# Output projection of a 16-head cross attention moved from a stage of its own into the loop over head pairs

**Trace summary.** The page is one execution under the profiler, slowest core; times in us unless marked ns, Lnnn a source line. Parts: engine busy times, 40 slices in busy tenths (PEclk is TensorE's granted clock), DMA queues, the critical chain, the costliest instruction groups (busy, mean ns, idle before and its releaser), DMA issues. The chain is left out here.

```text
span 2416.5 us, 37994 instructions
## 1 busy us (share of the span) xinstructions
PE 2304.9 (95%) x12683; PEld 1239.7 (51%) x12683; DVE 1802.8 (75%) x3165; ACT 1550.3 (64%) x2182; POOL 1026.2 (42%) x901
## 2 busy tenths in 40 slices
PE   5899798989999999999999999999999999999996
PEld 2688696545444444444444444444444444444445
DVE  7788614777887888787878888888788878876663
ACT  0377334757776777677767777777677677765551
POOL 5100011005454445454455454545445545557880
PEclk8899899979999999999999999999999999999997
DMA  1000114520000000000000000000000000000002
GB/s 69 0 1 1 55 43 152 216 103 14 14 14 16 23 18 12 17 24 14 14 17 23 19 12 19 23 14 16 14 23 19 12 24 18 14 16 27 18 7 87
DMA packets 81755, 75.04 MB, mean 31 GB/s; under 512 B 4856, under 2 KB 65048, under 8 KB 81184
## 3 DMA queue, kind: packets, MB, share of 16 engines
q1 hardware_dynamic: 81568, 72.67, 9.2%
HBM read 41.71 MB, written 30.95 MB: 30 GB/s over the span
## 5 line engine op out<-in xcount | busy, mean ns | idle before, releaser
L1282 POOL TENSOR_TENSOR den<-den,p_ring 128x416 f32<-128x416 f32 (+1 forms) x800 | 949.3, 1190 | 825.2 <-ACT p_ring L1443 825.2
L1443 ACT ACTIVATE p_ring<-banks_d 128x1024 f32<-128x1024 f32 (+1 forms) x816 | 827.7, 1022 | 145.2 <-PE banks_d L1303 112.8
L1551 DVE TENSOR_TENSOR den<-den,p_ring 128x608 f32<-128x608 f32 (+1 forms) x800 | 824.6, 1041 | 39.4 <-ACT p_ring L1443 35.0
L1317 PE MATMUL banks_d<-p_ring,v 128*64 128x512 f32 (+1 forms) x3264 | 827.1, 610 | 0.0
L1527 DVE CUSTOM_DVE_ANT_0 rise<-banks_d,rise 128x512 f32<-128x512 f32 x672 | 462.3, 688 | 244.2 <-PE banks_d L1340 240.7
L1453 ACT ACTIVATE rise<-banks_d 128x512 f32<-128x512 f32 x672 | 401.4, 597 | 232.1 <-PE banks_d L1340 231.4
L1303 PE MATMUL banks_d<-q,kk 64*128 64x512 f32 x3264 | 533.4, 402 | 0.0
L1303 PEld LDWEIGHTS banks_d<-q,kk 64*128 64x128 f32 x3264 | 300.0, 186 | 99.8 <-ACT p_ring L1443 29.2
L1317 PEld LDWEIGHTS banks_d<-p_ring,v 128*64 128x64 f32 (+1 forms) x3264 | 182.8, 135 | 320.4 <-issue 238.6
L1303 PE MATMUL banks_d<-q,kl 64*128 64x512 f32 x1632 | 327.2, 391 | 0.0
L1340 PE MATMUL banks_d<-ahead,q 64*128 64x512 f32 x1344 | 305.9, 444 | 6.4 <-DVE q L1540 3.0
(11 more groups left out here) (251 smaller groups left out, 2224.0 us busy)
## 6 DMA issues: line engine op xcount, KB each, us to landing
v_scratch<-v_stage SPq DMA_DIRECT2D x100, 256.0 KB, 2.0
v<-v_scratch SPq DMA_DIRECT2D x96, 256.0 KB
o_scratch<-o_raw SPq DMA_DIRECT2D x8, 512.0 KB, 4.1
o_all<-o_scratch SPq DMA_DIRECT2D x8, 512.0 KB, 7.4
up<-in_c_fc SPq DMA_DIRECT2D x8, 256.0 KB, 2.8
down<-in_c_proj SPq DMA_DIRECT2D x8, 256.0 KB, 3.2
ctxT<-in_ctxT SPq DMA_DIRECT2D x1, 1602.0 KB, 11.8
ctxT<-in_ctxT SPq DMA_DIRECT2D x1, 1600.0 KB, 8.3
```

Source lines behind the costliest of these rows:

```text
L1282: pool.tensor_tensor(acc, acc, new, ALU.add).then_inc(den_pool, 1)
L1317: last = pe.matmul(o_banks[rows, h, :], v[0:keys, ci % VRING, t % 4, rows], p_ring[0:keys, G % RING, head * BANK:(head + 1) * BANK], start ...
L1443: act.activation(p_ring[0:keys, G % RING, :].rearrange("p (b n) -> p b n", b=2), s_banks[0:keys, 2 * h:2 * h + 2, :], ACT.Exp, scale=scale ...
L1551: dve.tensor_tensor(acc, acc, new, ALU.add).then_inc(den_vector, 1)
```

**Old kernel.**

- time, median of 3: 2415.89 us (2414.97 to 2420.35)
- profiled execution, its own time: 2418.18 us
- span in the trace: 2416.5 us
- mean granted TensorE clock: 0.971
- TensorE matmul busy: 2304.9 us (95%)
- VectorE busy: 1802.8 us (75%)
- ScalarE busy: 1550.3 us (64%)
- GpSimd busy: 1026.2 us (42%)

**Computes.**

```python
def _L1_xattn_ref(x, context, ln_gamma, ln_beta, w_q, w_kv, w_out, b_out, gate):
    NUM_HEADS, DIM_HEAD, INNER, SCALE = 16, 64, 1024, 64 ** -0.5
    ...
    xn = _layernorm(x, ln_gamma, ln_beta)
    q = (xn @ w_q).reshape(B, SQ, NUM_HEADS, DIM_HEAD)
    kv = context @ w_kv
    ...
    scores = jnp.einsum('bqhd,bkhd->bhqk', q * SCALE, k)
    attn = jax.nn.softmax(scores, axis=-1)
    out = jnp.einsum('bhqk,bkhd->bqhd', attn, v).reshape(B, SQ, INNER)
    out = out @ w_out + b_out
    return out * jnp.tanh(gate[0])

def _ternary(w):                     # in the last feed-forward, for W1 and W2
    scale = jnp.maximum(jnp.mean(jnp.abs(w)), 1e-08)
    w_t = jnp.clip(jnp.round(w / scale), -1.0, 1.0)
    return w + jax.lax.stop_gradient(w_t - w)
...
x = x + _L0_xattn_ref(...)           # one head of 128
x = x + _L0_ffn_ref(...)             # eight experts, top two
x = x + _L1_xattn_ref(_layernorm(x), ctx_1024, ...)
x = x + _L1_ffn_ref(_layernorm(x), ...)
```

**Change tried.** After the sums of a pair are made (tile 1 of the next pair), ScalarE copies them over a part of `den` that is free by then, and at tile 5 TensorE transposes them, so that each query's sum stands on its partition; VectorE inverts 16 columns and multiplies them by tanh(gate). At tiles 9 and 17 TensorE multiplies the unscaled output of one query half by the rows of `w_out`, head by head (16 products of 64 x 128 by 64 x 128 in all a pair); ScalarE copies each 128 x 1024 result to SBUF, and VectorE adds it to x in eight operations of 128 columns, each with its own scale column. The spreading matmuls, the reciprocals over 128 x 512, the scaling of the heads, the DRAM tensor and `join_heads` go. The bias is added to x in the first pair, and the feed-forward's weights are quantised within the last pair. For the last pair itself these steps stand behind the loop.

```diff
         return "sums", p - 1
-    if i == 1 and b == 2 and p > 0:
-        return "spread", p - 1
+    if i == 1 and b == 1 and p > 0:
+        return "turn", p - 1
+    if i == 1 and b in (2, 4) and p > 0:
+        return "out", p - 1, b // 2 - 1
+    if i == 1 and b == 6 and not more:
+        return ("size",)
...
+        def totals(p):
+            return den[:, p % 2, 0, 0:BANK]
+        def y_part(p):
+            return den[:, p % 2, 1, :].rearrange("p (b n) -> p b n", b=2)
...
-                            pool.wait_ge(aux_full, full["sums", p - 2])
+                            pool.wait_ge(x_added, 2 * (p - 2) + 3)
...
-            def spread(p):
-                aux_free("spread", p)
-                pe.wait_ge(inverted, 4 * p + 4)
-                for h in range(HALVES):
-                    last = pe.matmul(aux[:, h, :], g.select[:, h, :], inverse[:, :], start=True, stop=True)
+            def turn_sums(p):
+                aux_free("turn", p)
+                for i in range(4):
+                    last = pe.transpose(aux[:, 0, i * P:(i + 1) * P], totals(p)[:, i * P:(i + 1) * P], g.ident[:, :])
                 last.then_inc(aux_full, 1)
 
+            def out_project(p, h):
+                aux_free("out", p, h)
+                pe.wait_ge(o_copied, 2 * p + 1 + h)
+                for i in range(4):
+                    for head in range(2):
+                        rows = slice(head * DH, (head + 1) * DH)
+                        last = pe.matmul(aux[:, head, i * P:(i + 1) * P], o_raw[rows, h, i * P:(i + 1) * P],
+                                         g.w_out[rows, p, :], start=True, stop=True)
+                last.then_inc(aux_full, 1)
+            def add_sizes():
+                aux_free("size")
+                pe.wait_ge(size_ready, 2)
+                pe.matmul(aux[:, 0, 0:2], g.ones[:, :], size[:, :], start=True, stop=True).then_inc(aux_full, 1)
+            pe.wait_ge(g.last_in, 16 * len(g.last_loads))
...
-                if h == 0 and p > 0:
-                    act.wait_ge(g.o_out, 16 * p)
                 act.activation(o_raw[:, h, :], o_banks[:, h, :], ACT.Copy).then_inc(o_copied, 1)
 
+            def keep_sums(p):
+                act.wait_ge(aux_full, full["sums", p])
+                act.activation(totals(p), aux[:, 0, :], ACT.Copy).then_inc(aux_act, 1)
+            def keep_out(p, h):
+                act.wait_ge(aux_full, full["out", p, h])
+                if p > 0 or h > 0:
+                    act.wait_ge(x_added, 2 * p + h + 1)
+                act.activation(y_part(p), aux, ACT.Copy).then_inc(aux_act, 1)
+            act.wait_ge(g.last_in, 16 * len(g.last_loads))
+            act.activation(g.gate[:, :], g.gate[:, :], ACT.Tanh).then_inc(gate_ready, 1)
...
+                    if work is not None and work[0] == "sums":
+                        keep_sums(p - 1)
+                    if work is not None and work[0] == "out":
+                        keep_out(p - 1, work[2])
+                    if p == PAIRS - 1 and t == 20:
+                        for i in range(2):
+                            act.activation(rise[:, i, :], g.w[:, i, :], ACT.Abs, accum_out=size[:, i:i + 1])\
+                                .then_inc(size_ready, 1)
...
+            keep_sums(PAIRS - 1)
+            for h in range(HALVES):
+                keep_out(PAIRS - 1, h)
...
-            def take_sums(p):
-                dve.wait_ge(aux_full, full["sums", p])
-                dve.tensor_copy(inverse[:, :], aux[:, 0, :]).then_inc(aux_dve, 1)
-                dve.wait_ge(aux_dve, after["sums", p][1])
-            def invert(part):
-                cols = inverse[:, part * P:(part + 1) * P]
-                dve.reciprocal(cols, cols).then_inc(inverted, 1)
-            def scale_output(p):
-                dve.wait_ge(aux_full, full["spread", p])
-                dve.wait_ge(o_copied, 2 * p + 2)
-                dve.tensor_tensor(o_raw[:, :, :], o_raw[:, :, :], aux, ALU.mult).then_inc(aux_dve, 1)
+            def invert(p):
+                dve.wait_ge(aux_full, full["turn", p])
+                dve.reciprocal(inverse[:, :, :], aux[:, 0, :].rearrange("p (i s k) -> p i s k", i=4, s=4)[:, :, :, 0])\
+                    .then_inc(aux_dve, 1)
+                dve.wait_ge(aux_dve, after["turn", p][1])
+                dve.tensor_scalar(inverse[:, :, :], inverse[:, :, :], g.gate[:, 0:1], None, ALU.mult).then_inc(inverted, 1)
+            def add_out(p, h):
+                dve.wait_ge(aux_act, after["out", p, h][0])
+                dve.wait_ge(inverted, p + 1)
+                for head in range(2):
+                    if head == 0:
+                        dve.wait_ge(x_added, 1 + 2 * p + h)
+                    else:
+                        dve.wait_ge(half_added, 2 + 2 * p + h)
+                    for i in range(4):
+                        x = g.x[:, 4 * h + i, :]
+                        last = dve.scalar_tensor_tensor(x, y_part(p)[:, head, i * P:(i + 1) * P],
+                                                        inverse[:, i, 2 * h + head:2 * h + head + 1], x, ALU.mult, ALU.add)
+                    last.then_inc(half_added if head == 0 else x_added, 1)
+            def add_bias():
+                dve.wait_ge(gate_ready, 1)
+                dve.tensor_scalar(g.b_out[:, :], g.b_out[:, :], g.gate[:, 0:1], None, ALU.mult).then_inc(half_added, 1)
+                dve.wait_ge(half_added, 1)
+                dve.tensor_tensor(g.x[:, :, :], g.x[:, :, :], g.b_out[:, :].unsqueeze(1).to_broadcast([P, QT, P]), ALU.add)\
+                    .then_inc(x_added, 1)
+            def ternary():
+                step = chain(dve, less_step)
+                dve.wait_ge(aux_full, full["size",])
+                dve.tensor_scalar(bound[:, 0, :], aux[:, 0, 0:2], 1.0 / (P * FF), 1e-8, ALU.mult, ALU.max).then_inc(aux_dve, 1)
+                dve.wait_ge(aux_dve, after["size",][1])
+                step(dve.tensor_scalar(bound[:, 0, :], bound[:, 0, :], 0.5, None, ALU.mult))
+                step(dve.tensor_scalar(bound[:, 1, :], bound[:, 0, :], -1.0, None, ALU.mult))
+                for i in range(2):
+                    step(dve.tensor_scalar(rise[:, i, :], g.w[:, i, :], bound[:, 1, i:i + 1], None, ALU.is_lt))
+                    step(dve.scalar_tensor_tensor(g.tern[:, i, :], g.w[:, i, :], bound[:, 0, i:i + 1], rise[:, i, :],
+                                                  ALU.is_gt, ALU.subtract))
+                    step(dve.tensor_tensor(g.tern[:, i, :], g.tern[:, i, :], g.w[:, i, :], ALU.subtract))
+                    step(dve.tensor_tensor(g.tern[:, i, :], g.tern[:, i, :], g.w[:, i, :], ALU.add))
...
-                        if work[0] == "sums":
-                            take_sums(p - 1)
-                        if work[0] == "spread":
-                            scale_output(p - 1)
+                        if work[0] == "turn":
+                            invert(p - 1)
+                        if work[0] == "out":
+                            add_out(p - 1, work[2])
+                        if work[0] == "size":
+                            ternary()
                         if work[0] == "q":
                             split_q(p + 2)
-                    if 2 <= t < 6 and p > 0:
-                        invert(t - 2)
-            take_sums(PAIRS - 1)
-            for part in range(4):
-                invert(part)
-            scale_output(PAIRS - 1)
-def join_heads(core, g):
...
+                    if p == 0 and t == 1:
+                        add_bias()
+            invert(PAIRS - 1)
+            for h in range(HALVES):
+                add_out(PAIRS - 1, h)
```

More of the change, by code:

```diff
@@ L838, in first_maxima @@
     g.ones_r = kept("ones_r", [P, P], F32R)
-    g.select = kept("select", [P, 2, P])
     g.v_out = [core.sem(f"v_out{i}") for i in range(V_STAGE)]
@@ L848, in first_maxima @@
         banks = core.psum("banks_m", [P, 8, BANK], ctx)
-        names = ("chained_m", "var_ready_m", "root_ready_m", "xn_ready_m", "turned_m", "xnT_ready_m", "pool_step_m",
+        names = ("chained_m", "var_ready_m", "root_ready_m", "xn_ready_m", "turned_m", "xnT_ready_m",
                  "q_full_m", "q_hi_ready_m", "q_low_ready_m", "kt_full", "kt_ready_m", "max_full_m", "max_act", "max_dve",
                  "v_full", "v_act", "v_dve", "ones_ready")
-        (chained, var_ready, root_ready, xn_ready, turned, xnT_ready, pool_step, q_full, q_hi_ready, q_low_ready,
+        (chained, var_ready, root_ready, xn_ready, turned, xnT_ready, q_full, q_hi_ready, q_low_ready,
          kt_full, kt_ready, max_full, max_act, max_dve, v_full, v_act, v_dve, ones_ready) = (core.sem(n) for n in names)
@@ L872, in _ @@
                 sp.wait_ge(g.v_out[i], 16 * len(range(i, units, V_STAGE)))
[L874 to L880, removed]
         @block.tensor
@@ L1182, in aux_order @@
             if work is not None:
-                event(work, **{"scalar" if work[0] == "last" else "vector": 1})
```

(52 more changed lines are left out.)

**Forecast.** TensorE's order, waiting for the shared PSUM banks, was taken to bound the loop, and a chain of single steps the end. Near 29 us lost against 21.5 saved gave about 7 us slower: 2423 us, range 2402 to 2438.

**Outcome.** Run time went up by 0.54%.

The changed kernel took 2430.12 us (median of 4, 2426.45 to 2431.74) against 2415.61 us (2414.97 to 2420.35) for the kernel before: 14.5 us slower, ratio 1.0054 with a 95% interval of 1.0036 to 1.0072.

The account below looks back on a forecast made before the run.

Parts of the forecast that it names:

- The end of the kernel: Behind the loop: a new chain of about 13 us replaces 34.8 us, so some 21 to 22 us go.
- The projections: Behind the loop: for each half 8 products at 0.27 us each, 2.1 us at most.
- the transposes: Behind the loop, in the new chain ahead of the inverse: about 1 us.
- TensorE's own work in the loop: Each of seven pairs loses 1.98 us of spreading, gains about 1 us transposes and 2 to 4 us products: about 2 us more.
- The piece of additions: In the loop: eight VectorE additions in one piece, 2.2 to 2.7 us, delay the next maximum; two a pair cost 1 to 1.5 us each.
- The last pair: Last pair of the loop, with the quantising: about 4 us longer.
- The sum: Whole kernel: near 29 us more in the loop against 21.5 us saved behind it, about 7 us slower.

**Why the prediction was right, and which of its terms were mis-sized.**

**The main cause.** The kernel got slower (2430.1 us against 2415.6 us) because in the traces the end gained 23.6 us and the loop lost 32.8 us. Most of the loop's loss, 3.3 us in each of six pairs or some 20 us, came from where VectorE's eight additions to x for each query half stand: in one piece of 2.32 us ahead of a running maximum that TensorE needs done before it may use the two shared PSUM banks again. With the additions left out of the first seven pairs the kernel took 2409.0 us beside 2419.0 us for the kernel before; with all additions made, but two at a time in places where VectorE was idle anyway, 2407.2 us beside 2418.5 us. So the same work, cut into pieces of two and put where VectorE idles, turns the change from 0.54% slower to 0.45% faster.

**The end of the kernel: right, a little small.** I put the new chain behind the loop at about 13 us against 34.8 us, 21 to 22 us saved; it took 11.2 us, 23.6 us saved. The projections were taken at up to 2.1 us for a half, from the old projection's 0.27 us a product, and took 1.16 us; the transposes took 0.66 us where I had 1. The 0.27 us was too dear a price for one reason more: the old projection began at half the clock. The stretches of the trace before (length, busy us of PE, PEld and VectorE with ScalarE and GpSimd idle, granted clock, DMA):

```profile
2368.07:2373.78 5.71, 5.71 (x27) 5.71 (x27) 4.57 (x5) 0.00 (x0) 0.00 (x0) 0.50 1.03 418
2373.78:2385.34 11.56, 11.55 (x103) 11.36 (x102) 0.00 (x0) 0.00 (x0) 0.00 (x0) 1.00 0.19 74
```

At the full clock it made 103 passes in 11.56 us, 0.11 us a pass, and a product is two passes. The new projection made its 16 passes in 1.16 us at a granted clock of 1.00, 0.07 us a pass. The Trainium skill's page "TensorEngine Tiling (Array Packing)", section "Tiling Modes", tells of products that use part of the rows running at the same time in one array; the trace agrees, with 0.07 us a pass of 64 rows against 0.11 us a pass of 128.

**TensorE's own work in the loop: mis-sized.** I forecast about 2 us more a pair: new transposes and products, less the spreading of the inverses over partitions that went. With products, copies and additions all left out of seven pairs the kernel took 2386.0 us, 2.9 us a pair less than with only the additions left out; and that kernel, which has the transposes but not the spreading, is 2.3 us a pair under the kernel before. The balance is +0.6 us: the two heads' products overlap (1.10 us a half, 2.2 us a pair, the lower end of my 2 to 4 us), and what the spreading had cost was more than its 1.98 us, since its result also held the banks for the scaling (0.40 us of wait) and the reciprocals delayed a maximum (0.18 us). With the transposes at 0.66 us these rows give 1.9 of the 2.3 us; the other 0.4 us are not traced.

**The piece of additions: mechanism and price right, the adding up too tight.** I gave each of two pieces 1 to 1.5 us of wait, with the wait for ScalarE's copy on top. TensorE waited 1.15 and 0.27 us for maxima after each, 1.42 us, and the additions cost 3.4 us a pair in all. But together with about 2 us of TensorE's own work these terms make 4 to 5 us a pair before the copy, and I wrote 4 to 4.5 us with it. A pair was 4.0 us longer only because the own work came to 0.6 us and not 2: two misses that cancel, which is luck in the number.

**The last pair: 5.0 us, forecast about 4.** 3.8 us of it are the quantising of the feed-forward's weights: 8.4 us of VectorE in one piece, behind which ScalarE waited 5.55 us and TensorE 1.70 us. About 1.6 us of the 3.8 (an estimate, from what such a stretch adds to other pairs) are TensorE's lower clock right behind that wait (granted 0.58 over 4 us), which I had not forecast. With the quantising moved behind the loop the last pair was 3.8 us shorter and showed no such stretch, but the end was 6.6 us longer, and the kernel's ratio was 1.0043 against 1.0054, no measurable difference. The other 1.2 us are what the projections, copies and transposes cost over the old spreading. This pair makes no maxima, and there the additions showed no cost: it took 195.1 us with them left out and 195.2 us with them made two at a time, in both runs with two stretches at the lower clock.

**The sum.** Forecast were 29 us in the loop against 21.5 us saved, 7 us slower. In the traces the loop grew by 32.8 us: about 27.4 us in the seven pairs without the steps of the clock, 4.8 us in such steps (five against two), 0.6 us ahead of the first copy. Less 23.6 us, and 0.9 us less behind them in the feed-forward, that makes the 8.3 us of the traces. So the traces come near the forecast in part by luck: the steps of the clock were no term of it, and without them the difference would be about 3.5 us. The medians differ by 14.5 us, twice the forecast. The traced run of the changed kernel was its fastest and that of the kernel before above its median, and only these runs can be looked into, so how the other 6.2 us lie is open. The clock may have a part in it: the traced run had a mean granted clock of 0.975, and the other three runs of the changed kernel, 2.2 to 5.3 us longer, 0.970.

**My explanation fell once on the way.** I had expected that spreading the additions, two at a time, over the ends of four tiles would bring 14 to 17 us; it brought nothing (2432.7 us, ratio 1.0058). A tile's end is no idle time of VectorE at two of these four tiles, and GpSimd's additions ran beside them, so that two additions took 1.50 us. With stand-ins of like length that read SBUF once, spreading to the same places did help: 2413.0 us spread, 2427.5 us in one piece. The places matter, then, and so does the longer time of the real additions there. The latter alone decides nothing: in the places where VectorE was idle anyway the mean addition still took 0.451 us instead of 0.347, and the kernel was as fast as with the additions left out (ratios 0.9955 and 0.9951). That the sharing of SBUF's read side with GpSimd is what lengthens them is the likely reason, not one that these runs set apart: the stand-ins also write one column where an addition writes 128.

**What to carry to other kernels.**

Where a buffer is handed back by an engine that works in order, new work on that engine costs by how late it makes the hand-back, not by its length: 4.6 us of additions a pair cost 3.4 us in one place and nothing measurable in another. Look in the timeline for the places where that engine waits for the one that binds, and put the work right ahead of those waits in pieces no longer than the wait; the busy share (75% for VectorE here, before and after) does not tell the two places apart. Spreading evenly is no substitute, above all when the pieces get longer beside another engine's work. And look at the granted clock before a price is taken from a row: the 0.27 us a product here came from a stretch whose first third ran at 0.50.

**What the runs showed of the hardware that I had not expected.**

A VectorE operation with two SBUF inputs lasted longer when GpSimd's ran beside it: one that began with a GpSimd operation of 1.08 us ended just after it, 1.24 us long. The mean of one addition went from 0.347 us in one piece to 0.616 us when spread out, while a maximum over 208 columns, with one SBUF input, stayed at 0.359 to 0.362 us. The Trainium skill's page "SBUF — State Buffer", section "Who interferes with whom", says that a VectorE instruction with two SBUF inputs contends with a GpSimd instruction that reads SBUF, and that a reduce does not; the traces agree in both.

Most pairs of one kernel come in two lengths, about 1.5 us apart. In the trace before, the same first microseconds of a pair, one line a stretch (length, busy us of each engine, granted clock, DMA):

```profile
1468.00:1472.00 4.00, 4.00 (x23) 2.17 (x24) 0.63 (x2) 3.41 (x6) 0.88 (x2) 1.00 0.19 57
1700.00:1704.00 4.00, 4.00 (x15) 2.27 (x13) 0.22 (x1) 2.74 (x5) 0.58 (x2) 0.67 0.22 65
```

The granted clock was 1.00 at one pair's start and 0.67 at another's, a stretch partly at 1.2 GHz instead of 2.4 GHz, with 15 matmul passes in 4 us instead of 23. Some 3 us ahead of both TensorE had waited 1.08 us for the pair's first product, the shift of its scores, and only one lost its clock. In every trace the pairs that are 1.5 us longer are pairs with such a stretch. The Trainium skill's page "TensorE: Matmul & The Clock Gate" says that the clock falls after the array has been idle; these rows agree in so far as the loss stands behind the place where TensorE idles longest in the loop before, but do not show why it comes in some pairs only. Another such place is the last pair with the quantising in it, behind TensorE's wait of 1.6 to 1.7 us; there too one of the seven traces with that wait shows no loss. With the additions spread over tile ends one loss stands at neither place (869 us of that trace). The pairs after the first had two such losses in the trace before the change, five after it, and two to six in the others, so part of the spread between runs of one kernel may lie here; that was not tried.
